# A scatter in one pass over split values, and a search of gates spread over the last stage

**Profiler page.** The page is one execution under the profiler, slowest core; times in us unless marked ns, Lnnn a source line. Parts: engine busy times, 40 slices in busy tenths (PEclk is TensorE's granted clock), DMA queues, the critical chain, the costliest instruction groups (busy, mean ns, idle before and its releaser), DMA issues.

```text
span 1707.0 us, 41081 instructions
## 1 busy us (share of the span) xinstructions
PE 1537.3 (90%) x9745; PEld 1279.9 (75%) x9745; DVE 1369.6 (80%) x5491; ACT 928.7 (54%) x2498; POOL 1163.8 (68%) x2066
## 2 busy tenths in 40 slices
PE   5999999999899989999999888888149999999997
PEld 4999999999788865555555567777138888888886
DVE  4999999999799959999999979999955656666552
ACT  1655655656577746667666667777024333433331
POOL 2777677676588846777777777776025777777777
PEclk8999999999999979999999999999559999999999
DMA  3211011010000000000000000000011111111100
GB/s 88 90 30 31 28 30 31 27 32 23 1 1 0 0 1 1 0 0 0 0 0 0 0 2 0 0 0 0 2 63 53 56 55 56 54 57 55 55 28 26
DMA packets 58428, 41.69 MB, mean 24 GB/s; under 512 B 3938, under 2 KB 57867, under 8 KB 58380
## 3 DMA queue, kind: packets, MB, share of 16 engines
q1 hardware_dynamic: 57304, 40.76, 7.6%
q10 hardware_dynamic: 1076, 0.37, 0.1%
HBM read 32.90 MB, written 8.22 MB: 24 GB/s over the span
## 4 chain that ended last, share of the span: by engine, by line
PE 66%; DVE 18%; issue 6%; ACT 4%; POOL 3%; DVEq 1%; DMA 1%; ACTq 0%; POOLq 0%; SPq 0%
PE bank L674 7%; PE bank L642 7%; PE bank L934 6%; PE bank L900 6%; PE bank L908 5%; PE bank L775 4%; PE bank L922 4%; PE bank L660 3%; PE bank L664 3%; PE bank L684 3%; PE bank L727 3%; ACT narrow L1064 3%; PE bank L782 2%; DVE wvo L1466 2%; DVE wide L1249 2%
## 5 line engine op out<-in xcount | busy, mean ns | idle before, releaser
L579 POOL TENSOR_SCALAR wide<-tokenrow,narrow 128x248 f32<-128x248 f32 x256 | 312.9, 1235 | 10.7 <-POOL narrow L576 9.1
L1140 ACT ACTIVATE narrow<-bank,cols 128x244 f32<-128x244 f32 x256 | 104.8, 460 | 249.2 <-PE bank L900 249.2
L1064 ACT ACTIVATE narrow<-bank,narrow 124x128 f32<-124x128 f32 x512 | 146.2, 374 | 110.3 <-PE bank L782 110.3
L1643 DVE TENSOR_SCALAR wide<-bank,cols 128x244 f32<-128x244 f32 x128 | 60.6, 473 | 163.3 <-PE bank L908 162.0
L775 PE MATMUL bank<-wx,narrow 128*124 128x512 f32 x256 | 127.9, 622 | 26.8 <-DVE wvo L1466 26.8
L674 PEld LDWEIGHTS bank<-wide 128*124 128x124 f32 x1024 | 123.1, 189 | 34.1 <-issue 29.3
L509 POOL TENSOR_TENSOR wide<-wide,narrow 124x512 f32<-124x512 f32 x128 | 130.4, 1040 | 9.2 <-DVE narrow L1291 9.2
L934 PEld LDWEIGHTS bank<-narrow,wide 128*124 128x124 f32 x1024 | 123.0, 189 | 8.6 <-DVE narrow L1626 3.8
L934 PE MATMUL bank<-narrow,wide 128*124 128x128 f32 x1024 | 124.2, 275 | 5.6 <-POOL wide L579 4.0
L674 PE MATMUL bank<-wide 128*124 128x128 f32 x1024 | 124.3, 275 | 4.3 <-ACT wide L977 4.3
L642 PE MATMUL bank<-wide 128*124 128x128 f32 x1024 | 124.0, 275 | 4.6 <-DVE wx L1226 4.6
(11 more groups left out here) (234 smaller groups left out, 4484.6 us busy)
## 6 DMA issues: line engine op xcount, KB each, us to landing
narrow<-idxrows SPq DMA_DIRECT2D x64, 236.4 KB
wide<-in_x_dram SPq DMA_DIRECT2D x64, 64.0 KB
wide<-in_x_dram SPq DMA_DIRECT2D x64, 62.0 KB
out_dram<-h SPq DMA_DIRECT2D x64, 62.0 KB
wide<-in_x_dram SPq DMA_DIRECT2D x64, 61.5 KB
out_dram<-h SPq DMA_DIRECT2D x64, 61.5 KB
w<-in_L_ffn_W_dram SPq DMA_DIRECT2D x1, 1024.0 KB
wide<-in_L_ffn_beta_w_dram SPq DMA_DIRECT2D x1, 512.0 KB
```

The source lines that it names most:

```text
L579: nc.gpsimd.tensor_scalar(E_PT[(r - 8) % 2][:, k, :], tokenrow[:, :], col[:, 0, k:k + 1], col[:, 1, k:k + 1], ALU.is_equal, ALU.mult).then ...
L1064: last = fn(C_t[:, c, e, :], bank[4 + 2 * c][0:P, e * D:(e + 1) * D], ACT.Copy, scale=C_c[s][:, c, E // 2 + e:E // 2 + e + 1])
L1140: fn(E_hm[k][:, f, :], bank[3 + k][:, f * Q4 * K:(f + 1) * Q4 * K], ACT.Gelu, bias=b1col[:, e0 + k, f:f + 1], scale=1.0).then_inc(e_hm, 1)
```

**Timings so far.**

| | before |
|---|---|
| time, median of 3 (range) | 1709.03 us (1705.9 to 1709.13) |
| profiled execution: time, span | 1708.81 us, 1707.0 us |
| mean granted TensorE clock, share of full | 0.965 |
| busy over the span: PE, DVE, ACT, POOL | 90%, 80%, 54%, 68% |
| from 1180 to 1230 us, of 50: PE, DVE, POOL | 21.18, 45.23, 11.12 us; granted clock 0.67 |
| from 1230 to 1280 us, of 50: PE, DVE, POOL | 19.99, 30.71, 10.41 us; granted clock 0.58 |
| from 1400 to 1500 us, of 100: PE, DVE, ACT, POOL | 98.30, 62.56, 38.02, 76.22 us; granted clock 1.00 |
| from 1650 to 1707 us, of 57: PE, DVE, POOL | 46.02, 18.61, 42.39 us |

**Task.**

```python
def _L1_ffn_ref(x, Wg, W1, b1, W2, b2):
    k = min(max(int(l * C / e), 1), l)            # 61
    S = jax.nn.softmax(x @ Wg, axis=-1)
    St = jnp.swapaxes(S, 1, 2)
    G, I = jax.lax.top_k(St, k)
    ex = jnp.take_along_axis(x[:, None], I[..., None], axis=2)
    hmid = jax.nn.gelu(jnp.einsum('bekh,ehf->bekf', ex, W1) + b1[None, :, None, :], approximate=False)
    out = jnp.einsum('bekf,efh->bekh', hmid, W2) + b2[None, :, None, :]
    vals = G[..., None] * out
    new_x = jnp.zeros_like(x).at[jnp.arange(b)[:, None, None], I].add(vals)
    return new_x
...
h = h + _L1_ffn_ref(_layernorm(h, axis=-1), ...)
```

**Modification.** The scatter becomes one pass in fp32r: `E_PT` holds 0 and 1 only, and the gate is multiplied into the values as they leave PSUM. The values are split into a high part (ScalarE) and the rest (VectorE's subtraction), which lie side by side as 256 columns of one matmul; VectorE adds both halves of the result to `h`, one after the other, ahead of the evictions of the experts' outputs. The scatter comes one step later, so the pipeline has one step more. Only the first group of gates is searched ahead of the stage; the other three are searched one round a step in steps 0 to 7, 12 to 19 and 24 to 31, and ranked and handed on in the steps behind those, for which 40 steps instead of 16 are written out ahead of the loop. The memsets of `E_vt` go from VectorE to GpSimd.

```diff
-    UE, LEADE, TAILE = 8, 16, 9
+    UE, LEADE, TAILE = 8, 40, 9
+    SPAN, RANKED = 12, 8
...
# gpsimd
+            for s in range(2):
+                nc.gpsimd.memset(E_vt[s], 0.0).then_inc(t_set, 1)
...
-                        nc.gpsimd.tensor_scalar(E_PT[(r - 8) % 2][:, k, :], tokenrow[:, :], col[:, 0, k:k + 1],
-                                                col[:, 1, k:k + 1], ALU.is_equal, ALU.mult).then_inc(e_PT, 1)
-            walk(pool, N, LEADE, UE, 8, phase_e)
+                        nc.gpsimd.tensor_scalar(E_PT[(r - 9) % 2][:, k, :], tokenrow[:, :], col[:, k:k + 1],
+                                                None, ALU.is_equal).then_inc(e_PT, 1)
+            walk(pool, N, LEADE, UE, 9, phase_e)
...
# tensor
-                b = t - 9
-                if is_live(b, N):
-                    pe.wait_ge(e_vt, b + 1)
+                b = t - 10
+                if is_live(b, N):
+                    s = (r - 10) % 2
+                    pe.wait_ge(e_vl, b + 1)
                     pe.wait_ge(e_PT, NB * (b + 1))
                     wait(pe, e_o, b)
                     for c in range(C):
                         for k in range(NB):
-                            last = mm(bank[7][0:P, c * D:(c + 1) * D], E_PT[(r - 9) % 2][:, k, c * P:(c + 1) * P], E_v[:, k, :],
+                            last = mm(bank[7][0:P, c * 2 * D:(c + 1) * 2 * D], E_PT[s][:, k, c * P:(c + 1) * P],
+                                      E_vs[s][:, k, :, :].rearrange("p w d -> p (w d)"),
                                       start=(k == 0), stop=(k == NB - 1))
...
# scalar, between the two gelus
+                b = t - 9
+                if is_live(b, N):
+                    act.wait_ge(e_vt, b + 1)
+                    wait(act, e_O, b - 1)
+                    copy(E_vs[(r - 9) % 2][:, :, 0, :], E_v).then_inc(e_vh, 1)
...
# vector, ahead of the stage
+            for k in range(rounds):
+                highest(0, k)
+                whose(0, k)
+                strike(0, k)
+            ranked(0)
+            slots_out(0)
             def phase_e(t, r):
+                group, turn = (t // SPAN + 1, t % SPAN) if isinstance(t, int) else (NG, 0)
+                searching = group < NG and turn < rounds
...
+                if searching:
+                    highest(group, turn)
                 b = t - 9
                 if is_live(b, N):
                     dve.wait_ge(e_VT, b + 1)
-                    wait(dve, e_O, b)
-                    v.tensor_copy(E_v.rearrange("p n d -> p (n d)"), bank[6][:, 0:NB * D]).then_inc(e_vt, 1)
+                    wait(dve, e_vl, b)
+                    v.tensor_tensor(E_v, bank[6][:, 0:NB * D].rearrange("p (n d) -> p n d", n=NB),
+                                    slotcol[:, 1, b, :].unsqueeze(2).broadcast_to([128, NB, D]),
+                                    ALU.mult).then_inc(e_vt, 1)
...
                     normalise(t, chunks(h[:, t]), chunks(E_x[s]), X_mean[:, t].unsqueeze(2), X_rstd[:, t], None, e_x)
+                if searching:
+                    whose(group, turn)
+                if group < NG and turn == RANKED:
+                    ranked(group)
+                if group < NG and turn == RANKED + 2:
+                    slots_out(group)
...
+                b = t - 9
+                if is_live(b, N):
+                    s = (r - 9) % 2
+                    dve.wait_ge(e_vh, b + 1)
+                    wait(dve, e_O, b - 1)
+                    v.tensor_tensor(E_vs[s][:, :, 1, :], E_v, E_vs[s][:, :, 0, :], ALU.subtract).then_inc(e_vl, 1)
+                b = t - 10
+                if is_live(b, N):
+                    part = bank[7][0:P, :].rearrange("p (c w d) -> p w c d", c=C, w=2)
+                    dve.wait_ge(e_O, b + 1)
+                    v.tensor_tensor(h[:, b], part[:, 0], h[:, b], ALU.add).then_inc(e_o1, 1)
+                    wait_apart(dve, e_o1, b + 1, c_set)
+                    v.tensor_tensor(h[:, b], part[:, 1], h[:, b], ALU.add).then_inc(e_o, 1)
                 if is_live(u, N):
                     down(0)
-                b = t - 9
-                if is_live(b, N):
-                    dve.wait_ge(e_O, b + 1)
-                    v.tensor_tensor(h[:, b], bank[7][0:P, 0:C * D].rearrange("p (c d) -> p c d", c=C), h[:, b],
-                                    ALU.add).then_inc(e_o, 1)
                 if is_live(u, N):
                     down(1)
-            walk(dve, N, LEADE, UE, TAILE, phase_e)
+                if searching:
+                    strike(group, turn)
+            walk(dve, N, LEADE, UE, TAILE + 1, phase_e)
```

More of the change, by code:

```diff
@@ L137, in audio_tower @@
             inv = early("inv", [NF, 2, TP])
+            wide = early("wide", [128, 64 * 256])
         E_P = [sb(f"E_P{s}", [P, C, E, K], F32R) for s in range(2)]
@@ L140, in audio_tower @@
         E_xl = [sb(f"E_xl{s}", [P, C, D], F32R) for s in range(2)]
-        sb("rest", [128, 3 * H * D + E * D + 2 * TP - 2 * C * E * K - 4 * C * D])
+        E_PT = [sb(f"E_PT{s}", [128, NB, TP], F32R) for s in range(2)]
+        E_vs = [sb(f"E_vs{s}", [128, NB, 2, D], F32R) for s in range(2)]
+        used = 2 * C * E * K + 4 * C * D + 2 * NB * TP + 4 * NB * D
+        early_words = 3 * H * D + E * D + 2 * TP
+        sb("rest", [128, early_words + 64 * 256 - used])
         h = sb("h", [P, N, C, D])
-        wide = sb("wide", [128, 64 * 256])
         narrow = sb("narrow", [128, 5600])
@@ L177, in audio_tower @@
         slotcol = sb("slotcol", [128, 2, N, NB])
-        T_ix = [sb(f"T_ix{s}", [128, KP], U32) for s in range(2)]
+        T_ix = sb("T_ix", [128, KP], U32)
         idxrows = nc.dram_tensor("idxrows", (N, E * K), F32).ap()
@@ L243, in audio_tower @@
             sem(s) for s in "t_mm t_cp t_id t_mm2 t_slot t_set".split()]
-        t_row = [sem(f"t_row{i}") for i in range(2)]
+        t_row = sem("t_row")
+        t_pad = sem("t_pad")
         e_col = sem("e_col")
+        e_o1 = sem("e_o1")
         e_ix = [sem(f"e_ix{i}") for i in range(IXB)]
-        t_own = [sem(f"t_own{i}") for i in range(2)]
-        (e_x, e_xh, e_xl, e_P, e_X, e_xe, e_PT, e_H, e_hm, e_V, e_v, e_VT, e_vt,
+        t_own = sem("t_own")
+        (e_x, e_xh, e_xl, e_P, e_X, e_xe, e_PT, e_H, e_hm, e_V, e_v, e_VT, e_vt, e_vh, e_vl,
          e_O, e_o) = [
             sem(s) for s in ("e_x e_xh e_xl e_P e_X e_xe e_PT e_H e_hm e_V e_v e_VT "
-                             "e_vt e_O e_o").split()]
+                             "e_vt e_vh e_vl e_O e_o").split()]
         e_out = [sem(f"e_out{i}") for i in range(2)]
@@ L366, in audio_tower @@
         NG = (N + GB - 1) // GB
[L367 to L375, removed]
+        assert LEADE >= SPAN * (NG - 1)
+        piece = carve(narrow, 4400)
+        T_w = piece(128, T + 3)
+        T_m8 = piece(128, KP)
+        T_if = piece(128, 2, KP)
+        T_gf = piece(128, 2, KP)
+        piece = carve(wide, 12800)
+        T_s = [piece(128, T + 3) for _ in range(NG)]
+        piece = carve(wide, used - early_words)
         E_xe = [piece(D, E, Q4, K) for _ in range(2)]
@@ L380, in audio_tower @@
         E_ix = [piece(P, EK) for _ in range(IXB)]
-        E_col = [piece(128, 2, NB) for _ in range(2)]
+        E_col = [piece(128, NB) for _ in range(2)]
         E_hm = [piece(D, FC, Q4 * K) for _ in range(2)]
@@ L423, in _, with ranks_out @@
             walk(sp, N, LEAD, U, 0, load)
-            for g in range(NG):
-                rows_g = min(GB, N - g * GB) * E
+            def ranks_out(g):
+                n = min(GB, N - g * GB)
                 sp.wait_ge(t_id, g + 1)
[L429 to L433, removed]
+                sp.dma_start(idxrows[g * GB:g * GB + n, :].rearrange("b (e k) -> (b e) k", k=K),
+                             T_if[0:n * E, 0, 0:K]).then_inc(t_row, 16)
+                sp.wait_ge(t_row, 16 * (g + 1))
+            ranks_out(0)
+            sp.wait_ge(t_slot, 1)
             def exchange(t, r):
@@ L438, in exchange @@
                     sp.dma_start(E_ix[r % IXB], rows(idxrows[t], P)).then_inc(e_ix[r % IXB], 16)
+                if isinstance(t, int) and t % SPAN == SPAN - 1 and 0 < (t + 1) // SPAN < NG:
+                    ranks_out((t + 1) // SPAN)
                 b = t - 13
@@ L566, in _ @@
             finish(N, U, TAIL, phase_d)
+            pool.wait_ge(d_S, N)
+            pool.wait_ge(d_T2, N)
+            for s in range(2):
+                nc.gpsimd.memset(E_vt[s], 0.0).then_inc(t_set, 1)
             def phase_e(t, r):
                 if isinstance(t, int) and t == 0:
+                    pool.wait_ge(t_slot, 1)
+                if isinstance(t, int) and t == GB:
+                    pool.wait_ge(t_slot, min(2, NG))
+                if isinstance(t, int) and t == LEADE - 1:
                     pool.wait_ge(t_slot, NG)
-                b = t - 8
+                b = t - 9
                 if is_live(b, N):
                     wait(pool, e_O, b - 1)
-                    col = E_col[(r - 8) % 2]
+                    col = E_col[(r - 9) % 2]
```

(78 more changed lines are left out.)

**Estimate beforehand.** VectorE alone was taken to set the time ahead of the last stage, and TensorE, busy 98.3 of 100 us, the stage. 1709 - 28 (earlier start) - 29 (steps) + 5 (extra step) = 1657 us, between 1634 and 1684 in 8 of 10 cases.

**Effect.** Change in run time: -4.5%.

The kernel takes 1631.05 us (median of 4 runs, 1629.49 to 1631.94) against 1707.86 us before (4 runs, 1705.9 to 1709.13): a ratio of 0.955, 95% interval 0.9534 to 0.9567. It is 77 us faster; the forecast was 1657 us, with 1634 us as its lower bound.

The account below looks back on a forecast made before the run.

Parts of the forecast that it names:

- the earlier start: Ahead of the last stage: with one group searched first and the memsets on GpSimd, the stage starts about 28 us earlier.
- the scatter itself: TensorE in the stage: eight passes of 256 columns take about 0.93 us instead of sixteen taking 1.75 us, 0.8 us less.
- the cost of the added pipeline step: Last stage: the extra step of the pipeline costs 5 us.
- VectorE's waits leave little slack: Stage steps: the reason given for expecting 5.9 us a step where nothing is searched, from 6.58 us before.
- the sum: Whole kernel: 1709 - 28 - 29 + 5 = 1657 us, the 29 us being saved in some 54 full steps.
- The step without search: Stage steps where nothing is searched: 5.9 us each expected, among some 54 full steps.
- VectorE's load: VectorE in each stage step: from 4.1 us to 5.2 us with a subtraction and a second 0.41 us addition.
- A round of search: About 17 stage steps also carrying a round of about 1.1 us: 6.4 us each instead of 5.9 us.
- The step before: Stage before the change: TensorE's 608 instructions in 100 us, 40 to a step, make 6.58 us a step.
- GpSimd's old 5.0 us fit: GpSimd in the stage steps: its 5.0 us of work still fit in the shorter step.
- The slower outcome: Stage: VectorE's order of waits paces every step, 54 steps of 7.6 us, ending at 1755 us; slower given 0.03.

**Why the prediction was wrong.**

**The main cause.** Most of the gain is TensorE's shorter scatter in a stage that TensorE paces. It fell from 1.75 to 0.94 us and the pitch of steps from 6.66 to 5.82 us, and with only the scatter changed the kernel took 1656.6 us against 1707.5: 51 us of the 77. Some 7 of these 51 us hang on GpSimd's compare, which has one operation instead of two. The rest is the search: with only the search moved it took 1679.8 us, 28 us less.

**Right: the earlier start.** The forecast took 28 us off the time ahead of the stage; it was 29.1, of which 1.1 us had already arisen ahead of the search (VectorE's last gate instruction ended at 1201.9 us instead of 1203.1). Two sizes within it were off and made up for each other: the search of the first group, put at 11 us, took 12.4, and the search before, put at two times 17.8 us, took 37.3 us with the copies into `slotcol` between its pairs.

**Right: the scatter itself, and the cost of the added pipeline step.** 0.8 us less was forecast from column counts and 0.81 measured; 5 us for filling the longer pipeline, 6.3 measured, and 4.9 with the scatter alone changed.

**Wrong: "VectorE's waits leave little slack".** This step set 5.9 us for steps without search, 6.4 us for 17 with a round, from 6.58 us before. These pitches make 54 steps 28.2 us shorter (29 in the sum); they became 43.5 us shorter. Three terms were off:

- The step without search: with no rounds in the stage the 54 steps took 312.6 us, 5.79 us each, which is 6.0 us less than 54 steps of 5.9. All of TensorE's saving came through. The reason is where the new work stands. Before, VectorE idled 2 to 3 us in each step ahead of the first eviction, waiting for the experts' matmuls (start, us, engine, line, operation, tiles, count, idle before):

```profile
1501.77 0.47 DVE L1643 TENSOR_SCALAR wide<-bank,cols 128x244 f32<-128x244 f32 x1 [2.26 <-PE bank L908]
...
1508.93 0.47 DVE L1643 TENSOR_SCALAR wide<-bank,cols 128x244 f32<-128x244 f32 x1 [2.79 <-PE bank L908]
```

The subtraction and both additions went into that time. With the additions between the two evictions of the experts' outputs instead the pitch was 6.25 us and the kernel took 1652.5 us. The forecast counted VectorE's load, 5.2 us of 5.9, and not at which point of its list the free time lay. The load itself was 4.8 us, as the compare (647 to 582 ns) and the normalisation (449 to 359 ns) became shorter along with GpSimd's work. But the load was not what mattered: with a second operation put back into GpSimd's compare VectorE was busy 5.2 us of each step, as forecast, and the pitch was still 5.85 us.

- A round of search was priced at 0.5 us in 17 steps, 8.5 us. With all 24 rounds left out the kernel was 3 us faster, and the 54 steps 2.8 us shorter: 5.7 us less than priced.
- The step before was 6.65 us, not the 6.58 us worked out from 608 instructions in a stretch of 100 us, which cuts steps at both ends: 3.6 us over 54 steps.

**Missing: the last nine scatters.** The sum counted 54 steps and left out the drain, which went from 46.8 to 36.9 us. GpSimd paces its end (before, TensorE's last two scatters waited 1.50 and 2.53 us for it), and the diff takes away one of the two operations of its compare; the forecast only asked whether GpSimd's old 5.0 us fit. Putting a second operation back cost 7.4 us, 5.8 of them in these nine. The other 4.1 us there came with the rest of the new scatter and were not taken apart; TensorE's shorter pass is one part, and the added pipeline step, which shifts what runs beside these nine, can be another.

The terms add up. Against the 29 us of the sum the 54 steps gave 14.5 us more (6.0, 5.7 and 3.6, less the 0.8 us by which 28.2 was rounded up). The drain gave 9.9, the end behind it 1.0 and the start 1.1 us, and the filling took 1.3 back. These are 25.2 of the 26 us between 1657 and 1631; the rest lies between the medians and the two profiled executions.

The slower outcome that the forecast weighed, VectorE pacing every step and 1755 us, did not occur; the run with the additions between the evictions shows a mild form of it.

The move of the `E_vt` memsets to GpSimd was not run by itself; it is part of the 28 us that came with the search, and so are the 40 steps written out ahead of the loop.

**What to carry to other kernels.**

To ask whether an engine can take more work, read at which point of its list it idles and who ends that wait, and not only its busy share: the same two additions cost nothing that shows in the pitch ahead of a wait, and 21 us behind it. Count the drain of a pipeline as a stage of its own, with its own pacing engine; an operand less on an engine that "fits" in the steady step may be worth several us there. Serial work ahead of a stage can be spread over the stage's steps where its engine idles in them: 24 rounds cost 3 us here, in a move that gave 28. The first portion, which the stage needs to begin, must be kept short.

**What the runs showed of the hardware.**

- GpSimd's compare of 128x248 elements took 962 ns with one operation and 1235 ns with two, same tiles and same output type otherwise. A second operation, with its scalar operand, is not free there.
- VectorE's compare into `E_P` took 582 ns beside the shorter GpSimd work and 654 ns beside the longer, with its own instruction unchanged. The Trainium skill, page "GPSIMD Engine Reference", section "Specifications", says that GpSimd's interfaces to SBUF are shared with VectorE and that certain VectorE instructions contend for them; the measured 72 ns agree with that on VectorE's side, though the runs do not show by which of the two engines' accesses.
- In fp32r a pass of 256 columns took 0.118 us (eight in 0.94 us, at the full granted clock); in f32 the sixteen passes of 128 columns took 1.75 us. Twice the columns in half the instructions took 0.54 of the time.
